# Pairwise field products with an MLP on one core: sums turned into rows of their own, first splits read from PSUM, later transposes

**Profiler page.** One profiled execution on the slowest core, in us unless ns is written; L12 is line 12 of the kernel. 1 busy time (PEld: TensorE's weight loads), 2 busy tenths in 40 slices (PEclk: granted clock), 3 DMA queues, 4 the chain that ended last, 5 costly groups with the idle time before them and its releaser, 6 DMA issues.

```text
span 773.8 us, 20751 instructions
## 1 busy us (share of the span) xinstructions
PE 720.1 (93%) x7600; PEld 474.2 (61%) x7600; DVE 650.5 (84%) x605; ACT 501.4 (65%) x3281; POOL 492.3 (64%) x518
## 2 busy tenths in 40 slices
PE   0268999999999999999999999999999999989997
PEld 0235666566666666666656666666666666656885
DVE  3657999799989998999899999999999999995311
ACT  3445776677747784867486758766777667684542
POOL 7777777777777777777777777777777774000000
PEclk9969999999999999999999999999999999999999
DMA  7731232222222223221422123122312221350100
GB/s 228 225 99 41 46 70 54 67 57 69 55 69 57 55 53 84 57 54 41 96 57 55 43 70 81 43 55 55 91 34 68 56 71 44 84 204 16 55 0 1
DMA packets 50333, 53.42 MB, mean 69 GB/s; under 512 B 16436, under 2 KB 37428, under 8 KB 50232
## 3 DMA queue, kind: packets, MB, share of 16 engines
q1 hardware_dynamic: 33848, 35.29, 15.8%
q0 software_dynamic: 16384, 16.81, 11.2%
HBM read 31.07 MB, written 4.33 MB: 46 GB/s over the span
## 4 chain that ended last, share of the span: by engine, by line
PE 74%; POOL 13%; issue 6%; DMA 3%; DVE 3%; ACT 1%; SPq 0%; DVEq 0%
PE t_ps L508 32%; PE z_ps L522 21%; POOL landing L455 8%; PE t_ps L498 8%; POOL nat L455 4%; PE x_ps L478 4%; PE t_ps L557 2%; DVE product L737 2%; PE t_ps L559 2%; PE t_ps L558 2%; DMA landing<-tbl,ids_sb 2%; DMA w_raw<-w 1%; PE t_ps L573 1%; PE t_ps L572 1%; PE t_ps L571 1%
## 5 line engine op out<-in xcount | busy, mean ns | idle before, releaser
L737 DVE TENSOR_TENSOR product<-t_ps,xt 128x1024 f32<-128x1024 f32 x368 | 432.6, 1215 | 36.7 <-PE t_ps L508 36.7
L455 POOL DMA_INDIRECT landing<-tbl,ids_sb x384 | 367.1, 956 | 117.0 <-issue 115.2
L619 ACT ACTIVATE product<-product 128x64 f32<-128x64 f32 x1536 | 368.2, 246 | 49.6 <-DVE product L737 45.1
L619 ACT ACTIVATION_READ_ACCUMULATOR product<-product 128x1 f32 x1536 | 293.8, 191 | 0.0
L508 PE MATMUL t_ps<-x_hi,k_hi 64*128 64x256 f32 x1600 | 247.9, 306 | 10.5 <-DVE x_lo L703 8.0
L508 PEld LDWEIGHTS t_ps<-x_hi,k_hi 64*128 64x128 f32 x1600 | 153.2, 188 | 158.2 <-DVE product L737 108.8
L508 PE MATMUL t_ps<-x_hi,k_lo 64*128 64x256 f32 x1600 | 227.6, 281 | 0.0
L508 PE MATMUL t_ps<-x_lo,k_hi 64*128 64x256 f32 x1600 | 227.4, 280 | 0.0
L522 PE MATMUL z_ps<-product,selector 128*32 128x512 f32 x1600 | 216.6, 614 | 0.5 <-DVE product L737 0.5
L508 PEld LDWEIGHTS t_ps<-x_hi,k_lo 64*128 64x128 f32 x1600 | 154.5, 189 | 2.4
L508 PEld LDWEIGHTS t_ps<-x_lo,k_hi 64*128 64x128 f32 x1600 | 154.0, 188 | 0.0
(11 more groups left out here) (45 smaller groups left out, 416.8 us busy)
## 6 DMA issues: line engine op xcount, KB each, us to landing
xe<-xt SPq DMA_DIRECT2D x128, 64.0 KB
xe<-xt SPq DMA_DIRECT2D x64, 128.0 KB
k_raw<-kern SPq DMA_DIRECT2D x15, 512.0 KB, 4.5
landing<-tbl,ids_sb POOLq DMA_INDIRECT x384
z_scratch<-z_stage SPq DMA_DIRECT2D x16, 256.0 KB
z_raw<-z_scratch SPq DMA_DIRECT2D x4, 1024.0 KB, 11.0
nat<-tbl,ids_sb POOLq DMA_INDIRECT x128, 2.5
z_scratch<-dense_t SPq DMA_DIRECT2D x64, 2.0 KB
```

The costliest lines, as they stand in the source:

```text
L455: pool.indirect_dma_start(out=to[:, t, a, :], out_offset=None, in_=tables[f][:, :], in_offset=bass.IndirectOffsetOnAxis(ap=ids_sb[:, c * T ...
L619: last = act.activation(place, place, ACT.Copy, accum_out=z_nat[:, t, block % 2, row:row + 1])
L737: dve.tensor_tensor(out, t, x, op=ALU.mult).then_inc(products_done, 1)
```

**Starting point.**

| | before |
|---|---|
| time, median of 3 | 777.9 us |
| profiled execution | 775.47 us, span 773.8 us |
| PE busy | 720.1 us (93%) |
| DVE busy | 650.5 us (84%) |
| ACT busy | 501.4 us (65%) |
| POOL busy | 492.3 us (64%) |
| PE busy from 0 to 45 us | 0.00, 1.55 and 5.98 us of 15 each |
| PE busy from 190 to 280 us | 89.84 us of 90 |
| gather, mean (384 and 128 of them) | 956 ns and 973 ns |

**Computes.**

```python
e = stack([tbl_f[ids[:, f]] for f in range(32)], axis=1)    # [2048, 32, 64], 32 tables, 496 pairs of fields
row, col = np.triu_indices(32, k=1)
z = einsum('bni,oni,bno->bn', e[:, row], kernel, e[:, col]) # kernel [64, 496, 64] -> z [2048, 496]
h = concatenate([z, dense_ctx], axis=1)                     # dense_ctx [2048, 16]
h = maximum(h @ W_top1 + b_top1, 0.0)                       # [512, 512]
h = maximum(h @ W_top2 + b_top2, 0.0)                       # [512, 256]
y = h @ W_top3                                              # [256, 1]
```

**Modification.** Four things are done. The sums of the nat items are kept for each chunk in a z_nat of two buffers with 96 columns and transposed (two transposes of 96 rows into x_ps instead of eight recorded matmul passes into z_ps); ScalarE copies them to nat_stage and they are stored to rows of their own, 14 items into the next chunk (item 60 of the last one). The last block of z and the dense rows get other places in DRAM, so the last block is stored by four DMAs, and the dense rows by four DMAs near the beginning instead of 64. In the first chunk, VectorE's splits of the fours and of the first 8 kernel parts read one operand from PSUM: for the parts ScalarE copies k_hi into a t_ps slot first, and the first contraction waits for 8 splits. The places of the fours in FOUR_AT move later. The rewritten building of ITEMS gives the same list as before.

```diff
-FOUR_AT = (-10, -7, -4, 0, 6, 12, 22, 32)
+FOUR_AT = (-10, -7, -4, 1, 9, 17, 27, 40)
-K_BEHIND_FOUR = (10, 12, 14, 16)
+K_BEHIND_FOUR = (8, 11, 14, 16)
+K_BY_PSUM = 8
+def nat_rows_at(g):
+    return [c for c in range(CHUNKS) if g == (c * N_ITEMS + 60 if c == CHUNKS - 1 else (c + 1) * N_ITEMS + 14)]
+def stores_of_block(n):
+    c, b = divmod(n, BLOCKS)
+    return (c * (BLOCKS + 3) + b + 1) + 3 * (b == BLOCKS - 1)
-        z_nat = sb("z_nat", [P, TILES, 2, P], F32, pair_phase)
+        z_nat = sb("z_nat", [P, 2, TILES, NAT_ROWS], F32, pair_phase)
+        nat_stage = sb("nat_stage", [P, CHUNK], F32, pair_phase)
+        def k_in_psum(n):
+            return t_ps[:, n % T_SLOTS].rearrange("p a s n -> p (a s n)").rearrange("p (s n) -> p s n", s=8)
...
             def finish_block(c, b):
+                if b < BLOCKS - 1:
+                    sp.dma_start(z_to(c, 2 * b * P, 2 * P).rearrange("(s p) n -> p s n", s=2), z_stage[:]).then_inc(z_stored, 16)
+                else:
+                    for i in range(4):
+                        sp.dma_start(z_to(c, LAST_AT + 2 * i * LAST_ROWS, 2 * LAST_ROWS).rearrange("(s r) n -> r s n", s=2),
+                                     z_stage[32 * i:32 * i + LAST_ROWS]).then_inc(z_stored, 16)
+            def store_nat(c):
+                sp.wait_ge(nat_copied, c + 1)
+                sp.dma_start(z_to(c, NAT_ROW_AT, NAT_ROWS), nat_stage[:NAT_ROWS]).then_inc(nat_stored, 16)
...
         def _(pe):
             def transpose_four(c, q, turns):
+                if 0 < n <= FOURS:
+                    pe.wait_ge(lo_made, n)
+                if turns:
+                    pe.wait_ge(nat_copied, turns)
...
             def contract(g):
+                if g == 0:
+                    pe.wait_ge(k_split_done, K_BY_PSUM)
...
-                if u % UNITS == UNITS - 1:
-                    add_nat(u // UNITS)
-            def add_nat(c):
+            def turn_nat(c, fours):
                 pe.wait_ge(nat_summed, (c + 1) * len(NAT))
-                for half in range(2):
-                    for t in range(TILES):
-                        last = pe.matmul(z_ps[:, half * CHUNK + t * P:half * CHUNK + (t + 1) * P], z_nat[:, t, half, :],
-                                         identity[:], start=False, stop=False, skip_group_check=True)
+                pe.wait_ge(hi_made, fours)
+                for t in range(TILES):
+                    last = pe.transpose(x_ps[:NAT_ROWS, 0, t * P:(t + 1) * P], z_nat[:, c % 2, t, :], identity[:])
...
         def _(act):
             def round_k(n):
                 act.wait_ge(k_loaded[n], 16)
                 act.activation(k_part(k_hi, n), k_part(k_raw, n), ACT.Copy).then_inc(k_rounded, 1)
+                if n < K_BY_PSUM:
+                    act.wait_ge(k_rounded, n + 1)
+                    if n >= T_SLOTS:
+                        act.wait_ge(k_split_done, n - T_SLOTS + 1)
+                    act.activation(k_in_psum(n), k_part(k_hi, n).bitcast(F32), ACT.Copy).then_inc(k_shown, 1)
+            def take_nat(c):
+                act.wait_ge(nat_turned, c + 1)
+                if c:
+                    act.wait_ge(nat_stored, 16 * c)
+                act.activation(nat_stage[:NAT_ROWS, :], x_ps[:NAT_ROWS, 0, :], ACT.Copy).then_inc(nat_copied, 1)
...
             def split_k(n):
+                if n < K_BY_PSUM:
+                    dve.wait_ge(k_shown, n + 1)
+                    hi = k_in_psum(n)
+                else:
+                    dve.wait_ge(k_rounded, n + 1)
+                    hi = k_part(k_hi, n).bitcast(F32)
+                dve.tensor_tensor(k_part(k_lo, n), k_part(k_raw, n), hi, op=ALU.subtract).then_inc(k_split_done, 1)
             def split_four(c, q):
-                dve.tensor_tensor(x_lo[:, n % X_SLOTS], xt[:, 2 * q:2 * q + 2, :], x_hi[:, n % X_SLOTS].bitcast(F32),
+                x = x_ps[:] if c == 0 else xt[:, 2 * q:2 * q + 2, :]
+                dve.tensor_tensor(x_lo[:, n % X_SLOTS], x, x_hi[:, n % X_SLOTS].bitcast(F32),
```

More of the change, by code:

```diff
@@ L38 @@
 NAT_FIELDS = 2 * NAT_TWOS
-NAT_AT = {2: (4, 8), 3: (12, 17), 4: (21, 26), 5: (31, 36), 6: (41, 45), 7: (50, 54)}
+NAT_AT = {4: (4, 8), 6: (12, 17), 8: (21, 26), 10: (31, 36), 12: (41, 45), 14: (50, 54)}
 standard = []
@@ L43 @@
     a, b, p = 2 * q, 2 * q + 1, q // 2
[L44 to L48, removed]
+    first = [NAT_TWOS if m in NAT_AT else 0 for m in (a, b)]
+    at = max(first)
+    rows = [(("row", m, k), ("row", m, k + 1)) for m, k0 in zip((a, b), first) for k in range(k0, at, 2)]
+    rows += [(("row", a, k), ("row", b, k)) for k in range(at, a)]
     inner = [(("x1", p, None), ("x2", p, None))] if q % 2 else []
@@ L53 @@
 ITEMS = [item for _, item in standard]
[L54 to L58, removed]
+for place, m, t in sorted((place, m, t) for m, places in NAT_AT.items() for t, place in enumerate(places)):
+    ITEMS.insert(place, ("nat", m, t))
+FIRST_ITEM = [min([ITEMS.index(item) for r, item in standard if r >= q] + [place for m in NAT_AT if m // 2 >= q for place in NAT_AT[m]])
               for q in range(FOURS)]
@@ L113, in inner_item, with z_row, nat_row @@
     return ITEMS.index((("x1", p, None), ("x2", p, None)))
[L116 to L121, removed]
-Z_ROWS = 2 * BLOCKS
[L126 to L135, removed]
+Z_ROWS = 2 * BLOCKS
+LAST_ROWS = 2 * (UNITS - (BLOCKS - 1) * UNITS_PER_BLOCK)
+LAST_AT = (Z_ROWS - 2) * P
+NAT_ROW_AT = LAST_AT + 8 * LAST_ROWS
+NAT_ROWS = len(NAT) * NAT_FIELDS
+DENSE_AT = NAT_ROW_AT + NAT_ROWS
+assert DENSE_AT + DENSE == Z_ROWS * P and NAT_ROWS <= P
+def z_row(j, half, group, h):
+    unit, item = divmod(STANDARD.index(j), 2)
+    quarter, r = 2 * item + group, 2 * (unit % UNITS_PER_BLOCK) + h
+    if unit // UNITS_PER_BLOCK == BLOCKS - 1:
+        return LAST_AT + (2 * quarter + half) * LAST_ROWS + r
+    return (2 * (unit // UNITS_PER_BLOCK) + half) * P + 32 * quarter + r
+def nat_row(m, group, e):
+    return (2 * list(NAT_AT).index(m) + group) * NAT_FIELDS + e
 K_PARTS = -(-NS // 8)
@@ L314, in build @@
         nat_summed = sem("nat_summed")
-        nat_added = sem("nat_added")
+        nat_turned = sem("nat_turned")
+        nat_copied = sem("nat_copied")
+        nat_stored = sem("nat_stored")
         z_copied = sem("z_copied")
@@ L320, in build @@
         k_rounded = sem("k_rounded")
+        k_shown = sem("k_shown")
         k_split_done = sem("k_split_done")
@@ L364, in load_k, with z_to, store_dense @@
                              kern[n, :, :min(8, NS - 8 * n), :]).then_inc(k_loaded[n], 16)
+            def z_to(c, row, rows):
+                w, part = divmod(c, 2)
+                return z_dram[w].rearrange("b p n -> (b p) n")[row:row + rows, part * CHUNK:(part + 1) * CHUNK]
             def finish_block(c, b):
-                w, part = divmod(c, 2)
                 n = c * BLOCKS + b
                 sp.wait_ge(z_copied, n + 1)
[L370 to L376, removed]
+                if b < BLOCKS - 1:
[7 more added lines that the diff above has]
+                sp.dma_start(z_to(c, NAT_ROW_AT, NAT_ROWS), nat_stage[:NAT_ROWS]).then_inc(nat_stored, 16)
+            def store_dense():
+                for w in range(WIDES):
+                    sp.dma_start(z_dram[w].rearrange("b p n -> (b p) n")[DENSE_AT:], dense_t[:, w * WIDE:(w + 1) * WIDE])\
                       .then_inc(dense_stored, 16)
@@ L393, in load_z @@
             def load_z(w):
-                sp.wait_ge(dense_stored, 16 * DENSE * (w + 1))
+                sp.wait_ge(dense_stored, 16 * WIDES)
+                sp.wait_ge(nat_stored, 16 * 2 * (w + 1))
+                sp.wait_ge(z_stored, 16 * stores_of_block(2 * (w + 1) * BLOCKS - 1))
                 sp.dma_start(z_raw[:, w], z_dram[w].rearrange("b p n -> p b n")).then_inc(z_loaded[w], 16)
@@ L407, in _ @@
             sp.dma_start(w3_sb[:], w3.rearrange("(p m) -> p m", p=P)).then_inc(small_loaded, 16)
+            store_dense()
             for c in range(CHUNKS):
@@ L410, in _ @@
                     fill_xe(c, p)
-                    if p == 2 and c and c % 2 == 0:
-                        store_dense(c // 2 - 1)
+                    if p == 1 and c:
+                        store_nat(c - 1)
                 for b in range(BLOCKS):
@@ L415, in _ @@
                         fill_xe(c + 1, 0)
+                    if b and c == CHUNKS - 1:
+                        store_nat(c)
                     finish_block(c, b)
@@ L422, in _ @@
                             load_z(w)
-            store_dense(WIDES - 1)
             load_z(WIDES - 1)
@@ L461, in _, with transpose_four @@
         def _(pe):
-            pe.wait_ge(constants, 4)
-            def transpose_four(c, q):
+            pe.wait_ge(constants, 3)
+            def transpose_four(c, q, turns):
                 n = c * FOURS + q
@@ L525, in sum_unit @@
                 last.then_inc(summed, 1)
-            def add_nat(c):
+            def turn_nat(c, fours):
                 pe.wait_ge(nat_summed, (c + 1) * len(NAT))
-                for half in range(2):
```

(50 more changed lines are left out.)

**Effect.** Faster: a run takes 1.1% less time than it did.

The changed kernel takes 769.21 us (median of 4 runs, 766.3 to 769.85) beside 777.63 us for the kernel before (4 runs): a ratio of 0.9887, 95% interval 0.9869 to 0.9905, or 8.4 us less. The profiled execution took 769.04 us with a span of 767.2 us, 6.6 us less than the 773.8 us of the one before. The profiled execution of the kernel before (775.47 us) was itself some 2 us faster than its median, so the traces account for 6.6 of the 8.4 us.

The account below looks back on a forecast made before the run. TensorE was taken to bound the kernel from about 60 us on, after mostly waiting for gathered rows in the first 45 us. The sum was 777.9 - 7.0 - 3 - 2 + 0.5 = 766.4 us, between 762 and 771.

Parts of the forecast that it names:

- the transposed sums: TensorE, each chunk: two transposes at 0.29 us replace adding ScalarE's sums into z at 1.16 us; eight chunks give 7.0 us.
- the later places: TensorE after 80 us: later transposes remove most of the 2.6 us of waits for landing rows, say 2 us.
- TensorE was taken to bound the kernel from 60 us on: From about 60 us: TensorE busy 89.84 us of 90, so what it no longer does comes off the end.
- The kernel splits: Start: VectorE splits with both operands in SBUF hold up GpSimd's gathers; one operand in PSUM brings the start forward 3 us.
- Eight more ScalarE copies: Before the first contraction: copies of about 1.06 us each, expected to fit under the gathers while ScalarE waits.
- The transposes of the last sums near the end: Near the end: the turn stands ahead of the last items and waits for ScalarE's sums, which may return half a microsecond.
- The way to a slower kernel: Start: ScalarE's copy, split, load chain limits; copies (8.5 us), x_lo waits and later transposes' waits give 780 us; slower 0.06.

**Why the forecast held in its range, and which steps of it failed.**

**The measured outcome and its main cause.** The forecast was 766.4 us (762 to 771), the time 769.21 us: 8.4 us gained where 11.5 had been forecast (from 777.9). The main cause of the gain is that the row of 512 back-to-back gathers by GpSimd, which limits the changed kernel, was given more room at both ends. The places of the transposes lie later, so that TensorE waits less for the gathers and has less work left behind the last one: with the old places alone put back the kernel took 775.17 us, some 6 us more, although its last gather ended at 650.42 us, as in the changed kernel (650.39). And the row is held up less at the start: with the old splits alone put back the kernel took 771.3 us, 2.1 us more. The part that had been given the largest sum, the transposed sums of ScalarE, adds nothing that the runs can tell: without it (and without the new dense stores), and with the other two, the kernel took 768.03 us beside 779.73 for the kernel before. That is a ratio of 0.9861, with all parts 0.9887, and the intervals overlap. In the traces that kernel begins chunk 1 5.3 us before the kernel before (111.87 against 117.15) and takes 4.7 us less for chunks 1 to 6 (480.1 against 484.8); from there to the end it takes 1.8 us more. An earlier start alone is not enough: with the old places chunk 1 began at 112.22 us, and the waits for landing rows took back most of it.

The total came near the forecast because two errors offset each other: 7.0 us were forecast for the transposed sums, which gave nothing measurable, and 2 us for the later places, which gave about 6. That the time fell into the range is in this part luck.

**TensorE was taken to bound the kernel from 60 us on, so that what it no longer does comes off the end, 7.0 us.** This is the main step that failed. The saving itself was right: the step of 1.16 us a chunk became two transposes, and a chunk in which nothing is waited for fell from 80.1 to 79.3 us, 0.8 us where 0.87 was forecast. But 64 gathers at 1.25 us take 79.9 us. TensorE busy 89.84 us of 90 was read as a limit with room behind it; there were 0.2 us of room in 80, and none with the hold-ups of the gathers: in the kernel before TensorE had met them twice (waits of 1.5 and 1.1 us), and its gathers of chunks 1 to 7 took 562.8 us, 80.4 a chunk. Once its own chunk was under 79.9 us, TensorE met the gathers in chunk 3 and followed them: the chunks 3 to 6 took 79.9, 82.2, 80.6 and 80.2 us. Over chunks 1 to 6 the two traces differ by 3.3 us where 6 x 0.8 = 4.8 us and the removed waits should have shown, and even that 3.3 us is not the sums' doing alone, since chunk 1 of the kernel before took 3.1 us over its usual 80.1. TensorE waited 1.5 us there for landing rows, until 149.5 us, and then its granted clock was 0.53 from 150 to 152 us and 0.62 from 152 to 154 us, most of that stretch at the lower of its two levels (1.2 and 2.4 GHz). Two runs show the cap. With 6 of 64 gathers left out in each of chunks 1 to 7 the six chunks from 1 to 6 took 79.3 us each in the mean and the kernel 762.05 us. With six transposes a chunk added and all gathers done, it took 766.75 us, not more than the changed kernel.

The profile before had the evidence: GpSimd's gathers of 0.94 us with 0.30 us of issue between them run without a pause from 3.0 to 650.4 us. The page's 64% busy hides this, since the issue time is not counted and the last 123 us have no gathers.

**The kernel splits were said to hold up the gathers at the start, and reading one operand from PSUM to give back 3 us.** Right in mechanism, somewhat too large in size: 2.1 us by the times. In the kernel before, gathers that began under splits of two SBUF operands took up to 1.97 us instead of 0.94; with the operand in PSUM none of the first 16 was longer than 1.10 us, the second four was transposed at 25.73 us instead of 29.54, and chunk 1 began 3.6 us earlier. With the old splits put back alone, a gather of 1.96 us under the splits returned, chunk 1 began at 116.45 us instead of 113.58, and the last gather ended 2.6 us later. What the row of gathers had gained by the end of chunk 0 it lost again under the short splits of the later chunks (6.0 us in chunks 1 to 7, 3.5 us before the change), so the last gather ended where it had before. The Trainium skill, page "SBUF — State Buffer", section "Who interferes with whom", says that a VectorE instruction with two SBUF inputs contends with a GpSimd instruction that reads SBUF, and that one with at most one SBUF input, outside the two-port modes, does not: the traces agree, with 0.94 us against up to 1.97 us for a gather. The same section infers that a tensor_tensor leaves descriptor generation alone; here this operation, a subtraction in float32, does lengthen GpSimd's indirect DMAs (splits from 20.82 us in the trace before, a split at 303.14 us in the one after). A gather also reads its indices from SBUF, and no run here separates that read from the making of the descriptors.

**Eight more ScalarE copies were expected to fit under the gathers.** Right. The copies took 1.03 us each, eight splits were done at 26.13 us (24.91 plus 1.22), and the first contraction at 28.83 us followed the x_lo of the second four, begun at 28.00 and done at 28.69, so the wait for eight splits was not the last one.

**Later transposes were to remove most of the 2.6 us that TensorE waits for landing rows, say 2 us.** This step failed too: the waits did not fall, and the worth was three times the 2 us. The waits rose to 5.2 us, since TensorE had become faster than the gathers; with six more transposes a chunk for TensorE to do there was none. And the later places are worth about 6 us, because a four that is transposed at item 9 instead of 6, or 17 instead of 12, needs its gathers that much later, and less TensorE work remains behind it: with the old places the waits were 10.2 us and the time 775.17 us. A later place was priced by the waits it removes in the kernel before; it had to be priced by those it prevents in the kernel after.

**The transposes of the last sums near the end were priced at half a microsecond more.** The wait had that size; what it cost by itself was not measured. TensorE waited 0.5 us for ScalarE before them. From the start of chunk 7 to the end the changed kernel took 172.1 us against 171.8; TensorE waited 2.7 us for a product in it, and after that wait its granted clock was 0.65 from 678 to 680 us and 0.50, the lower level, from 680 to 682 us. The kernel with six more transposes a chunk waited 1.3 us at that place, kept 1.00 and took for this stretch 171.0 us (764.2 less 593.2).

**The way to a slower kernel** (the chain of copy, split and load through ScalarE becomes the start's limit) did not come: the first contraction came 3.8 us earlier, and chunk 1 began 3.6 us earlier.

What stays open: how the later places and the splits would do without each other and without the transposed sums; that was not run. Where the 1.8 us lie by which the medians differ more than the traces (8.4 against 6.6) is not known. Why the median of the kernel with six more transposes lies 2.5 us below that of the changed kernel is read from the gathers (1.6 us lost in chunks 1 to 7 against 6.0) and from the missing waits, but the intervals overlap, so it is no proven gain.

**What to carry to other kernels.**

Before a saving on the busiest engine is counted, work out the period of every other engine over one chunk, with the issue time between its instructions: here 79.9 us of gathers stood behind 80.1 us of TensorE, and the saving could be worth 0.2 us a chunk. A queue that runs without a pause from its first instruction to its last can be the limit even at 64% busy; its levers are its start, its stalls and the distance from its last item to the end of the kernel. Place the consumers of such a queue as late as their users allow, and see that no VectorE operation with two SBUF inputs is running when one of its instructions begins.

**What the runs showed of the hardware that was not expected.**

- A gather is lengthened also by the short splits of later chunks: 1.34 us instead of 0.94 under a split of 128x512 that took 0.68 us. Only a split that is already running when the gather begins does it, and the gather then ends 0.81 to 0.83 us after the split (all 30 long gathers of the changed kernel from 110 us on). How many are hit depends on the alignment of the two engines: over chunks 1 to 7 the gathers lost 3.5 us in the kernel before, 6.0 us in the changed kernel, 1.6 us with six more transposes a chunk, and 0.9 us with the sums added into z.
- An engine that runs slightly behind a queue can end sooner than one that runs into it. In one profiled execution of each, chunks of a steady 79.9 to 80.0 us with no wait reached chunk 7 at 593.25 us, and chunks that could take 79.3 us reached it at 595.08.
- The six added transposes cost 0.6 us a chunk (79.3 to 79.9) where 0.145 us each had been read from a row of four in 0.58 us: a row of two takes 0.42 us in the timeline and a row of eight 1.08, so each one more takes 0.11.
